# A fused two-layer attention kernel: the transposed masks laid by ScalarE, bias and high parts on GpSimd, a second p buffer at the end

## What was changed

In every step, ScalarE lays the mask of the second half's transposed scores too (`lay_second`, J), and TensorE's `put_mask(mask_k)` at N1 falls away except in the last group. The float16 copy of h's high parts goes from ScalarE to GpSimd (G); the bias of the output projection is no longer laid into PSUM by ScalarE but added by GpSimd to the copy in SBUF (A), except in the last two groups. VectorE's memset of the sum banks falls away, since the first matmul there now starts the accumulation. GpSimd issues a group's store one step later. In the last two groups, the exponentials of the first half go to a buffer of their own (`p_last`), one finishing part of an earlier group moves behind `I2`, ScalarE adds the mean and widens gamma for two parts, and orders change.

```diff
 def mask_scores_T(g, a):
     if a:
-        pe.wait_ge(smax_ready, UNITS * (g + 1) + HC)
+        pe.wait_ge(laid_second, HC * (g + 1))
     else:
         pe.wait_ge(p_ready, UNITS * g + HC)
-    put_mask(mask_k)
+        put_mask(mask_k)
+def lay_second(g, i):                                    # ScalarE
+    act.wait_ge(smax_ready, UNITS * (g + 1) + i + 1)
+    nc.scalar.activation(sc_ps[i][:], mask_n[:, 1].unsqueeze(1).to_broadcast([P, HC, N]),
+                         ACT.Copy).then_inc(laid_second, 1)
 # values: p_half(g, j) is p_last for the last group's first half, p_sb[:, j] else
-                          p_sb[:, j, i, b], start=False, stop=True, ...
+                          p_half(g, j)[:, i, b], start=(u == 0), stop=True, ...
 def exps(g, u):
-    if u == 0:
+    if u == (HC if g == STEPS - 1 else 0):
         wait(act, pv_psum, UNITS * g)
 def invert_sums(g, part):                                # VectorE
-    if g < STEPS - 1:
-        nc.vector.memset(sum_ps[:, 0:2, :], 0.0).then_inc(sum_cleared, 1)
+def h_high(t, par, b):                                   # GpSimd, was ScalarE
+    nc.gpsimd.tensor_copy(h_parts[:, par, 0, b], h_sb[:, b]).then_inc(hhi_ready, 1)
+def bias_o(g, b):                                        # GpSimd
+    pool.wait_ge(o_ready, G * g + b + 1)
+    nc.gpsimd.tensor_tensor(o_sb[:, b], o_sb[:, b], bproj_sb[:], ALU.add).then_inc(o_biased, 1)
 # PE
-ORDER = "Q0 Y0 Y1 Y2 Y3 E0 Q1 R0 Q2 R1 K0 S0 O0 Q3 L0 O1 N1 E1 O2 L1 V0 O3 K1 S1 P0 P1 P2 P3 V1 M0"
+ORDER = "Q0 Y0 Y1 Y2 Y3 E0 Q1 R0 Q2 R1 K0 S0 O0 Q3 L0 O1 N1 E1 O2 L1 O3 V0 K1 S1 P0 P1 P2 P3 V1 M0"
 # ACT
-ORDER = "R0 Q0 R1 H0 R2 Y0 E0 E1 E2 Q1 E3 C0 B0 Q2 H1 R3 O0 H2 H3 B1 C1 Q3 O1 B2 E4 O2 E5 B3 E6 E7 G0 G1 G2 G3 L0 O3 V0 N0 N1 N2 N3 M0 A0 V1"
+ORDER = "R0 Q0 R1 R2 Y0 E0 E1 E2 Q1 E3 C0 Q2 R3 C1 O0 J0 J1 J2 J3 Q3 O1 E4 O2 E5 E6 O3 E7 L0 V0 G0 G1 N0 N1 N2 N3 M0 A0 V1"
 # DVE
-ORDER = "I0 Q0 I1 I2 O0 Q1 O1 Q2 S0 S1 S2 S3 Q3 B0 L0 X0 X1 L1 B1 B2 B3 G0 S4 S5 S6 S7 U0 F0 M0 F1 F2 F3"
+ORDER = "I0 Q0 I1 I2 O0 Q1 O1 Q2 S0 S1 S2 S3 X0 Q3 B0 L0 X1 L1 B1 B2 B3 G0 S4 S5 S6 S7 U0 F0 M0 F1 F2 F3"
 # POOL
-ORDER = "C0 B0 H0 H1 B1 C1 B2 H2 H3 B3 C2 C3 X0 N0 W0 W1 W2 W3 K0 B4 B5 B6 B7 D0 D1"
+ORDER = "G0 H0 D0 G1 H1 D1 G2 C0 H2 C1 G3 A0 H3 C2 C3 B0 B1 A1 A2 A3 X0 B2 B3 B4 B5 B6 B7 N0 W0 W1 W2 W3 K0"
```

More of the change, by code:

```diff
@@ L122, in build @@
         p_sb = sb("p_sb", [P, DC, HC, G, N])
+        p_last = sb("p_last", [P, HC, G, N])
         pv_sb = sb("pv_sb", [P, G, DC, N])
@@ L133, in build @@
         ve_last = sb("ve_last", [P, 2 * G])
+        ones_sb = sb("ones_sb", [P, 1])
         rstd_last = sb("rstd_last", [P, 2 * G])
@@ L153, in o_ps, with p_half @@
             return sum_ps[:, 2:4].rearrange("p c n -> p (c n)")
+        def p_half(g, j):
+            return p_last if g == STEPS - 1 and j == 0 else p_sb[:, j]
         def values_ps(g, i):
@@ L218, in build @@
         o_biased = sem("o_biased")
-        sum_cleared = sem("sum_cleared")
+        bias_laid = sem("bias_laid")
+        laid_second = sem("laid_second")
         stats2 = sem("stats2")
@@ L234, in build @@
         rest_last = sem("rest_last")
+        mean_added = sem("mean_added")
+        ones_ready = sem("ones_ready")
+        wide_last = sem("wide_last")
+        scaled_last = sem("scaled_last")
         mask_psum = sem("mask_psum")
@@ L238, in build @@
         laid_first = sem("laid_first")
-        max_cleared = sem("max_cleared")
         xg = x.rearrange("(g b) n d -> g n b d", b=G)
@@ L427, in transpose_max @@
                 pe.wait_ge(smax_twice, t + 1)
[L428 to L431, removed]
                 nc.tensor.matmul(sum_ps[:, 1, :], smax[:].rearrange("p i s j b -> p (i s j b)"), identf[:], is_transpose=True,
@@ L483, in values @@
                         wait(pe, oT_ready, 2 * g)
-                    wait(pe, sum_cleared, g)
                     wait(pe, o_ready, G * min(g, STEPS - 2))
@@ L488, in values @@
                     nc.tensor.matmul(values_ps(g, u // PAIR)[HD * i:HD * (i + 1), u % PAIR], v_sb[:, par, b, HD * h:HD * (h + 1)],
-                                     p_sb[:, j, i, b], start=True, stop=True)
+                                     p_half(g, j)[:, i, b], start=True, stop=True)
                 for i in range(HC):
-                    mm = nc.tensor.matmul(sum_ps[HD * i:HD * (i + 1), 0], sel_sum[:, u], p_sb[:, j, i, b],
-                                          start=False, stop=True, skip_group_check=True)
+                    mm = nc.tensor.matmul(sum_ps[HD * i:HD * (i + 1), 0], sel_sum[:, u], p_half(g, j)[:, i, b],
+                                          start=(u == 0), stop=True, skip_group_check=True)
                 mm.then_inc(pv_psum, 1)
@@ L514, in project_o @@
                 pe.wait_ge(olo_ready, G * g + b + 1)
-                pe.wait_ge(o_biased, G * g + b + 1)
+                if g >= STEPS - 2:
+                    pe.wait_ge(bias_laid, G * (g - (STEPS - 2)) + b + 1)
+                else:
+                    wait(pe, o_ready, G * g + b)
                 if b == 0:
@@ L522, in project_o @@
                     for j in range(DC):
-                        mm = nc.tensor.matmul(o_ps(g, b), o[:, b, j], w[:, j], start=False, stop=True, skip_group_check=True)
+                        mm = nc.tensor.matmul(o_ps(g, b), o[:, b, j], w[:, j], start=(g < STEPS - 2 and k == 0 and j == 0), stop=True,
+                                              skip_group_check=True)
                 mm.then_inc(o_psum, 1)
-            ORDER = ("Q0 Y0 Y1 Y2 Y3 E0 Q1 R0 Q2 R1 K0 S0 O0 Q3 L0 O1 N1 E1 O2 L1 V0 O3 K1 S1 P0 P1 P2 P3 V1 "
+            ORDER = ("Q0 Y0 Y1 Y2 Y3 E0 Q1 R0 Q2 R1 K0 S0 O0 Q3 L0 O1 N1 E1 O2 L1 O3 V0 K1 S1 P0 P1 P2 P3 V1 "
                   "M0").split()
@@ L583, in rectify, with first_high @@
                                      scale=rstd1[:, par, b:b + 1]).then_inc(h_ready, 1)
[L585 to L590, removed]
+            def first_high(b):
+                act.wait_ge(h_ready, b + 1)
+                nc.scalar.activation(h_parts[:, 0, 0, b], h_sb[:, b], ACT.Copy).then_inc(hhi_ready, 1)
             def take_masks():
@@ L630, in exps @@
                 act.wait_ge(st_psum, DC * g + j + 1)
-                if u == 0:
+                if u == (HC if g == STEPS - 1 else 0):
                     wait(act, pv_psum, UNITS * g)
-                nc.scalar.activation(p_sb[:, j, i], sc_ps[i][:], ACT.Exp, scale=SCALE).then_inc(p_ready, 1)
+                nc.scalar.activation(p_half(g, j)[:, i], sc_ps[i][:], ACT.Exp, scale=SCALE).then_inc(p_ready, 1)
             def take_pv(g, i):
@@ L656, in put_bias @@
                     act.wait_ge(o_ready, G * (g - 1) + b + 1)
-                elif g == STEPS - 2 and b:
+                elif b:
                     act.wait_ge(p_ready, UNITS * STEPS)
-                elif g == STEPS - 2:
+                else:
                     act.wait_ge(v_ready, 2 * STEPS - 1)
[L661 to L665, removed]
+                nc.scalar.activation(o_ps(g, b), bproj_sb[:], ACT.Copy, scale=OS * WS).then_inc(bias_laid, 1)
             def add_l0(g, b):
@@ L672, in add_l0, with add_mean, widen_last @@
                                      bias=l0[:, g % SLOTS, b:b + 1]).then_inc(l0_added, 1)
-            ORDER = ("R0 Q0 R1 H0 R2 Y0 E0 E1 E2 Q1 E3 C0 B0 Q2 H1 R3 O0 H2 H3 B1 C1 Q3 O1 B2 E4 O2 E5 B3 E6 "
-                  "E7 G0 G1 G2 G3 L0 O3 V0 N0 N1 N2 N3 M0 A0 V1").split()
+            def add_mean(g, b):
+                act.wait_ge(mv2_ready, G * g + 2)
+                act.wait_ge(l0_added, G + b + 1)
+                nc.scalar.activation(x_sb[:, g % SLOTS, b], x_sb[:, g % SLOTS, b], ACT.Identity,
+                                     bias=mv_last[:, G + b, 0:1]).then_inc(mean_added, 1)
+            def widen_last(g, b):
+                act.wait_ge(ones_ready, 1)
+                act.wait_ge(rstd_formed, 1)
+                if b == 0:
+                    act.wait_ge(tw_ready, G * (STEPS - 2))
+                nc.scalar.activation(w2_sb[:, b], gamma_sb[:], ACT.Identity, bias=ones_sb[:, 0:1],
+                                     scale=rstd_last[:, G + b:G + b + 1]).then_inc(wide_last, 1)
+            def lay_second(g, i):
+                act.wait_ge(smax_ready, UNITS * (g + 1) + i + 1)
+                nc.scalar.activation(sc_ps[i][:], mask_n[:, 1].unsqueeze(1).to_broadcast([P, HC, N]),
+                                     ACT.Copy).then_inc(laid_second, 1)
+            ORDER = ("R0 Q0 R1 R2 Y0 E0 E1 E2 Q1 E3 C0 Q2 R3 C1 O0 J0 J1 J2 J3 Q3 O1 E4 O2 E5 E6 O3 E7 L0 V0 "
+                  "G0 G1 N0 N1 N2 N3 M0 A0 V1").split()
             FIRST = ("R0 R1 H0 H1 R2 R3 Q0 Q1 H2 H3 Q2 Q3 Z0 Z1 V0 V1 N0 N1 N2 N3 M0 L0").split()
-            LAST = ("E0 E1 E2 E3 Y0 B0 E4 E5 E6 E7 C0 C1 A0 B1 B2 B3 Y0+ O0 B0+ O1 B1+ O2 B2+ O3 C0+ B3+ C1+ "
-                  "G0+ G1+ G2+ G3+ O0+ O1+ O2+ O3+").split()
+            LAST = ("E0 E1 E2 E3 Y0 B0 E4 E5 E6 E7 C0 C1 A0 B1 B2 B3 G2 G3 Y0+ O0 B0+ O1 B1+ O2 B2+ C0+ O3 "
```

(82 more changed lines are left out.)

## What the kernel has to compute

```python
h = jnp.maximum(_layernorm(x, axis=-1), 0.0)        # x: 128 graphs x 128 nodes x 256, float32
x = x + _L0_gnn_ref(h, adj, adj, L0_gnn_b)          # max over nodes, then relu: one number per row
h = jnp.maximum(_layernorm(x, axis=-1), 0.0)
x = x + _L1_gnn_ref(h, w_qkv, w_proj, b_proj, ln_gamma, ln_beta, adj)

def _L1_gnn_ref(...):
    qkv = x @ w_qkv                                  # 8 heads of 32
    attn = softmax(where(attn_mask == 0, -inf, q @ k.T * hd ** -0.5))
    o = attn @ v @ w_proj + b_proj
    return o + layernorm(o) * ln_gamma + ln_beta
```

## Where the time went without the edit

| what | before |
|---|---|
| median of three runs | 728.37 us |
| the profiled execution: its own time / its span in the trace | 730.72 / 728.9 us |
| TensorE busy (PE), share of the span | 695.2 us, 95% |
| VectorE (DVE) | 613.4 us, 84% |
| ScalarE (ACT) | 584.1 us, 80% |
| GpSimd (POOL) | 433.3 us, 59% |
| chain that ended last | PE 89%, DVE 4%, ACT 2%, POOL 2%, issue 2% |
| granted TensorE clock, share of full speed | 0.989 |

### Profiler output for the unedited kernel

One profiled execution on the slowest core, in us unless ns is written; L12 is line 12 of the kernel. 1 busy time (PEld: TensorE's weight loads), 2 busy tenths in 40 slices (PEclk: granted clock), 3 DMA queues, 4 the chain that ended last, 5 costly groups with the idle time before them and its releaser, 6 DMA issues.

```text
span 728.9 us, 36772 instructions
## 1 busy us (share of the span) xinstructions
PE 695.2 (95%) x15639; PEld 481.3 (66%) x15639; DVE 613.4 (84%) x1487; ACT 584.1 (80%) x1295; POOL 433.3 (59%) x748
## 2 busy tenths in 40 slices
PE   6889999999999999999999999999999999999982
PEld 2456667776666677766677666677767667777661
DVE  3658888898898888889888888888988988897778
ACT  4677888888888878888888788888888888888763
POOL 5424565666567566656655656655665665665475
PEclk9999999999999999999999999999999999999997
DMA  7342646656664556676454556556575646645221
GB/s 189 98 89 64 112 83 101 106 103 103 104 118 76 104 103 105 98 111 106 89 104 104 104 91 105 99 94 110 99 109 98 113 92 94 105 75 60 32 32 58
DMA packets 107715, 69.94 MB, mean 96 GB/s; under 512 B 71840, under 2 KB 105376, under 8 KB 105632
## 3 DMA queue, kind: packets, MB, share of 16 engines
q1 hardware_dynamic: 91232, 51.86, 34.2%
q0 software_dynamic: 16320, 15.73, 18.1%
HBM read 34.01 MB, written 32.51 MB: 91 GB/s over the span
## 4 chain that ended last, share of the span: by engine, by line
PE 89%; DVE 4%; ACT 2%; POOL 2%; issue 2%; DMA 0%; DVEq 0%; SPq 0%; POOLq 0%; ACTq 0%
PE a_ps L379 22%; PE sum_ps L523 12%; PE a_ps L391 11%; PE pv_ps L488 8%; PE sum_ps L491 8%; PE sc_ps L451 7%; PE sc_ps L422 7%; PE a_ps L361 5%; PE sc_ps L400 5%; PE pv_ps L508 2%; PE sc_ps L461 2%; DVE smax L767 1%; ACT p_sb L633 1%; POOL h_parts L988 1%; ACT h_sb L582 1%
## 5 line engine op out<-in xcount | busy, mean ns | idle before, releaser
L633 ACT ACTIVATE p_sb<-sc_ps 128x512 f32<-128x512 f32 x256 | 142.8, 603 | 32.3 <-PE sc_ps L461 28.2
L767 DVE TENSOR_REDUCE smax<-sc_ps 128x4 f32<-128x512 f32 x256 | 158.3, 679 | 1.9 <-PE sc_ps L422 1.8
L994 POOL TENSOR_TENSOR oT_lo<-oT,oT_hi 128x256 f16<-128x256 f32 x128 | 85.2, 677 | 91.1 <-ACT oT_hi L646 91.1
L379 PE MATMUL a_ps<-hT,w_hi 128*128 128x512 f16 x512 | 133.0, 382 | 2.4 <-DMA hT<-h_parts 2.4
L491 PE MATMUL sum_ps<-p_sb,sel_sum 128*32 128x128 f32 x2048 | 104.6, 274 | 0.0
L488 PE MATMUL pv_ps<-p_sb,v_sb 128*32 128x128 f32 x2016 | 103.3, 276 | 0.6 <-ACT o_sb L652 0.6
L625 ACT ACTIVATE sc_ps<-mask_n 128x512 f32<-128x512 bf16 x128 | 76.3, 601 | 31.8 <-DVE smax L767 31.8
L755 DVE TENSOR_TENSOR qk_lo<-a_ps,qk_hi 128x512 f16<-128x512 f32 x128 | 86.2, 673 | 18.5 <-ACT qk_hi L614 17.5
L1046 POOL DMA_DIRECT2D out<-y_sb x60 | 73.1, 1223 | 41.6 <-DMA out<-in_x 24.9
L988 POOL TENSOR_TENSOR h_parts<-h_sb,h_parts 128x256 f16<-128x256 f32 x128 | 85.0, 688 | 20.0 <-ACT h_parts L590 17.2
L582 ACT ACTIVATE h_sb<-x_sb,shift,rstd 128x256 f32<-128x256 f32 x128 | 78.4, 615 | 6.6 <-POOL shift L981 6.6
(11 more groups left out here) (146 smaller groups left out, 1713.7 us busy)
## 6 DMA issues: line engine op xcount, KB each, us to landing
x_sb<-in_x SPq DMA_DIRECT2D x124, 128.0 KB
out<-in_x SPq DMA_DIRECT2D x120, 128.0 KB, 2.6
out<-y_sb POOLq DMA_DIRECT2D x60, 256.0 KB, 4.6
w_sb<-in_L_gnn_w_qkv SPq DMA_DIRECT2D x1, 768.0 KB, 7.0
hT<-h_parts SPq DMA_TRANSPOSE x33, 5.4
x_sb<-in_x SPq DMA_DIRECT2D x1, 512.0 KB
out<-t_sb SPq DMA_DIRECT2D x4, 128.0 KB, 1.8
out<-h_sb SPq DMA_DIRECT2D x4, 128.0 KB, 1.8
```

What stands on the lines that cost most here:

```text
L379: mm = nc.tensor.matmul(a_ps[c % 2][:].rearrange("p (b n) -> p b n", b=G), w[:, dc, col:col + P], hT[:, par, part, :, dc], start=(k == 0), ...
L633: nc.scalar.activation(p_sb[:, j, i], sc_ps[i][:], ACT.Exp, scale=SCALE).then_inc(p_ready, 1)
L767: nc.vector.tensor_reduce(smax[:, i, 0, j], sc_ps[i][:], AX.X, ALU.max).then_inc(smax_ready, 1)
L994: nc.gpsimd.tensor_tensor(oT_lo[:, b], oT[:, b], oT_hi[:, b], ALU.subtract).then_inc(olo_ready, 1)
```

## Forecast, written ahead of the run

TensorE was taken to bound the kernel; the mask's 14 us would return almost wholly as waits for ScalarE, leaving the end's gain: 728.4 - 1.8 = 726.6 us. Predicted 726.5 us, range 718 to 732.

## On the chip

The edit cost 1.4% of the run time.

| | before | after |
|---|---|---|
| median | 728.31 us (4 runs) | 739.02 us (4 runs, 738.04 to 740.45) |
| ratio, 95% interval | 1 | 1.0144 [1.0124, 1.0164] |
| the profiled execution: its own time / its span | 730.72 / 728.9 us | 738.42 / 736.6 us |
| granted TensorE clock, share of full speed | 0.989 | 0.989 |

A forecast was written before the change was run, and what follows sets the result against it.

The forecast's parts named there:

- TensorE bounds the kernel, and what leaves its queue counts: Whole kernel: TensorE, busy 95% of the span, sets the time; the put leaving its queue costs 0.46 us a step.
- The saved mask is lost again in a wait for ScalarE: Second transposed scores: they wait some 0.4 us a step for ScalarE's four lays, leaving almost nothing of the 14 us.
- Eight more operations of GpSimd fit its idle time, and the moved work doesn't end the step: Each step: GpSimd's eight more operations should fit its idle time; copies and bias work move among engines not ending the step.
- The exponentials of the last group come 1.8 us earlier: The end: with a buffer of their own, ScalarE's last exponentials and what follows come up to 1.8 us earlier.
- The prediction's own way to a slower kernel: Each step: GpSimd's queue delays low parts or slows VectorE's maxima, 0.2 us a step, 6 us, 733 us; slower 0.23.

## Review

### Why the prediction was wrong

**The main cause.** The change put GpSimd's work on h into the stretch in which VectorE finishes the LayerNorm (`t_sb`, `y_sb`) and forms the reciprocals of the softmax sums, and its widening of gamma further into that stretch. VectorE's operations beside it got longer (the first pair of `t_sb` 1.02 to 1.32 us, the last pair of `y_sb` 0.88 to 1.43 us), so that TensorE's spread of the reciprocals, whose matmuls had waited for nothing there, came 0.84 us later in a typical step; the mask that ScalarE took over gave back 0.37 us. Shown from three sides: with the same work, but GpSimd's stores ahead of its copies, the kernel took 728.6 us in place of 739.0; with the copies also held until the reciprocals were written, 720.1 us; and the kernel before, given two GpSimd operations a step that nothing reads, went from 728.7 to 735.9 us.

**TensorE bounds the kernel, and what leaves its queue counts: right for the kernel before.** In 19 of 28 middle steps TensorE had no gap, and in the changed kernel putting the mask back on it cost 9.8 us (748.8 us). The term was somewhat too large: the mask was taken at 0.46 us a step and gave 0.37. The sum had the scores follow the projection's last matmul by 0.11 us, and they follow it by 0.20.

**The saved mask is lost again in a wait for ScalarE: wrong.** The prediction took ScalarE's four lays of the mask at 601 ns each, one behind the other, behind an eviction that ends at 362.41 in the trace before, and so had the scores start where they had. In the trace after, the eviction starts at 367.42 and the first lay at 367.70, 0.28 us later and not 0.38, and the four take 2.15 us and not 2.40. The recorded duration of one (592 ns) overlaps with the next; the distance between two is (2.15 - 0.59) / 3 = 0.52 us. That is 0.35 us less than summed, nearly the whole of what the mask had cost, and the lays end just before TensorE is ready. It was close: the scores start 0.06 us behind the lays' end, so lays that ended later would have held them.

**Eight more operations of GpSimd fit its idle time, and the moved work doesn't end the step: wrong, and this is the step that decided.** GpSimd did have the time in the steps (its busy time went from 433.3 to 566.9 us), and TensorE shows no wait for its low parts. But the prediction counted only when GpSimd would be done, not what ran beside it. It also gave VectorE's path to the reciprocals no cost, since TensorE showed no gap there. That path had next to no slack: in the kernel before VectorE stood idle for 0.15 us ahead of the reciprocal, and behind it the spread started 0.06 us after VectorE had written the pair, the same 0.06 us as in the changed kernel, where it waits. The prediction's own way to a slower kernel was GpSimd's longer queue delivering its low parts late or slowing VectorE's row maxima, at 0.2 us a step. The maxima kept their time (679 to 681 ns); the finishing operations got longer, and the spread came 0.84 us later.

The trace before had the price. At its end GpSimd adds beta four times, and VectorE's finishing pairs beside it take twice their 0.88 us:

```profile
697.54 3.57 POOL L1024 TENSOR_TENSOR x_sb<-x_sb,beta_sb 128x256 f32<-128x256 f32 x4
697.84 1.82 DVE L826 SCALAR_TENSOR_TENSOR t_sb<-o_sb,mv,w_sb 128x256 f32<-128x256 f32 x2
...
699.58 1.81 DVE L832 SCALAR_TENSOR_TENSOR y_sb<-t_sb,base,beta_sb 128x256 f32<-128x256 f32 x2
```

The Trainium skill's page "SBUF — State Buffer" states under "Who interferes with whom" that a VectorE instruction with two SBUF inputs contends with a GpSimd instruction that reads SBUF, and that a reduction never does. These rows agree with it: `t_sb` and `y_sb` have two inputs in SBUF and got longer, the maxima are reductions that read PSUM and kept their time.

**The exponentials of the last group come 1.8 us earlier: wrong.** The exponentials' own buffer took the wait for the old one away, but another came last. In the changed kernel they start 4.34 us after the last transposed maximum (708.57 - 704.23), where they had started 3.54 us after it (699.57 - 696.03):

```profile
699.82 4.16 POOL L1082 TENSOR_TENSOR x_sb<-x_sb,beta_sb 128x256 f32<-128x256 f32 x6
...
705.82 2.18 POOL L1076 TENSOR_SCALAR w_sb<-gamma_sb,rstd 128x256 f32<-128x256 f32 x4
706.34 1.31 DVE L852 SCALAR_TENSOR_TENSOR t_sb<-o_sb,mv,w_sb 128x256 f32<-128x256 f32 x2 [2.31 <-POOL w_sb L1076]
...
707.90 0.61 PE L467 MATMUL sc_ps<-crow,ms_sel 32*128 32x128 f16 x16 [2.62 <-DVE crow L804]
...
708.57 1.57 ACT L639 ACTIVATE p_last<-sc_ps 128x512 f32<-128x512 f32 x3 [2.68 <-PE sc_ps L467]
```

GpSimd adds beta ahead of the widening in its new order, VectorE waits 2.31 us for the widening, and the row of maxima behind it holds TensorE for 2.62 us. From the last transposed maximum to the end the profiled spans took 32.9 us before (728.9 - 696.03) and 32.4 us after (736.6 - 704.23): 0.5 us won in place of 1.8. The bias additions belong to this: without them the widening came in time, and the end took 28.9 us.

### What to carry to other kernels

Before work goes to an engine with idle time, look at what its neighbour does in that stretch: here idle GpSimd slots lay beside VectorE operations that two more GpSimd operations lengthened by 0.6 us, and only the order of GpSimd's queue, with one wait in it, decided between 739 and 720 us. A path on which the matmuls show no wait can still have no slack; compare the end of the producer with the start of the consumer. Sum a row of operations on one engine by the distance between their starts, not by the recorded duration of one.

### What the runs showed of the hardware

A VectorE operation on 128x256 float32 with two inputs in SBUF (`t_sb`, `y_sb`) took 0.47 to 0.48 us alone. Where one started while GpSimd's copy or low part of h was under way, it ended 0.27 to 0.29 us after GpSimd's operation had ended, in each of the 28 middle steps of the changed kernel: beside the copy (359.21 to 359.77 in the timeline after) it took 0.61 us, beside the low part (359.85 to 360.57) 0.89 us. The two added operations of the kernel before did the same, with 0.62 and 0.95 us. One step of the changed kernel, operation by operation:

```profile
359.43 0.61 DVE L852 SCALAR_TENSOR_TENSOR t_sb<-o_sb,mv,w_sb 128x256 f32<-128x256 f32 x1
...
359.97 0.89 DVE L858 SCALAR_TENSOR_TENSOR y_sb<-t_sb,base,beta_sb 128x256 f32<-128x256 f32 x1
...
360.78 0.61 DVE L858 SCALAR_TENSOR_TENSOR y_sb<-t_sb,base,beta_sb 128x256 f32<-128x256 f32 x1
```

So its end was set by GpSimd's end. The page "SBUF — State Buffer" of the Trainium skill says under "Terms" of the two engines' shared ports that the loser "fully blocks". The first two rows agree with it as far as VectorE's end goes; the 0.28 us are less than the 0.47 us of an operation alone, and which part of it went on during the wait they do not show.

The cost goes both ways: GpSimd's copy of 128x256 took 0.39 us alone and 0.56 us beside `t_sb`. Copies of 0.84 to 0.87 us are another matter. They began within the record of a store that GpSimd was issuing and ended 0.41 us after that record did, close to the copy's time alone, whatever VectorE ran.

A VectorE operation with one input in PSUM and one in SBUF kept its time: the product of values and reciprocals (`oT`) took 691 ns in both kernels, beside GpSimd's operations too.

Issuing a store from GpSimd cost VectorE nothing where nothing else ran beside it: with the stores first the `y_sb` pair took 0.87 us beside a store's 1.24 us. In the changed kernel the second operation of the pair, the last row above, took 0.61 us beside a store; no run shows why.
